# A decoder layer on one core: steps of the recurrence in another order, and the first round of attention

**Profile.** The page is one execution under the profiler, slowest core; times in us unless marked ns, Lnnn a source line. Parts: engine busy times, 40 slices in busy tenths (PEclk is TensorE's granted clock), DMA queues, the critical chain, the costliest instruction groups (busy, mean ns, idle before and its releaser), DMA issues. The chain is left out here.

```text
span 1915.6 us, 32761 instructions
## 1 busy us (share of the span) xinstructions
PE 1617.7 (84%) x9596; PEld 1040.1 (54%) x9597; DVE 1479.5 (77%) x2444; ACT 1097.1 (57%) x2470; POOL 1243.0 (65%) x920
## 2 busy tenths in 40 slices
PE   7787877778788777884578999998999999999997
PEld 5454544445454444452246666665677555555686
DVE  6899899999999999999856888887634444444488
ACT  5777777787778777775324555554422333333325
POOL 2988888899888888988756788883411333333300
PEclk9899999999899999987679999998999999999999
DMA  8645455444545544445246665443155222222262
GB/s 228 143 102 125 110 133 132 99 105 98 121 111 133 133 116 106 98 103 138 63 111 158 187 178 165 147 141 95 60 196 207 85 85 85 85 85 85 73 264 88
DMA packets 179287, 238.30 MB, mean 124 GB/s; under 512 B 24715, under 2 KB 115726, under 8 KB 177071
## 3 DMA queue, kind: packets, MB, share of 16 engines
q1 hardware_dynamic: 160606, 200.64, 40.6%
q0 software_dynamic: 9888, 27.80, 4.1%
q10 hardware_dynamic: 8656, 8.18, 1.5%
HBM read 172.15 MB, written 65.90 MB: 124 GB/s over the span
## 5 line engine op out<-in xcount | busy, mean ns | idle before, releaser
L709 DVE TENSOR_TENSOR_SCAN ps_h<-ps_h,inject 128x1024 f32<-128x1024 f32 x160 | 365.8, 2287 | 24.5 <-ACT ps_h L540 24.5
L370 POOL TENSOR_TENSOR inject<-common,bc_n 128x2048 f32<-128x2048 f32 x63 | 285.4, 4542 | 86.3 <-issue 65.4
L370 POOL TENSOR_TENSOR inject<-dx_n,bc_n 128x2048 f32<-128x2048 f32 x64 | 290.1, 4545 | 0.0
L540 ACT ACTIVATE ps_h<-delta_n,a_neg 128x256 f32<-128x256 f32 x512 | 213.1, 462 | 64.0 <-DVE hc L722 44.3
L1522 ACT ACTIVATE expT<-ps_t 128x512 f32<-128x512 f32 x256 | 148.8, 595 | 175.8 <-PE ps_t L2025 174.3
L540 ACT ACTIVATE ps_h<-common,a_neg 128x256 f32<-128x256 f32 x512 | 211.9, 463 | 45.2 <-DVE hc L722 35.1
L1673 DVE TENSOR_REDUCE neg_max<-ps_s 128x2 f32<-128x512 f32 x256 | 173.0, 680 | 83.1 <-PE ps_s L2014 80.9
L379 POOL TENSOR_TENSOR h_pool<-h_pool,bc_n 128x1024 f32<-128x1024 f32 x96 | 226.5, 2360 | 0.0
L709 DVE TENSOR_TENSOR_SCAN h_pool<-ps_h,inject 128x1024 f32<-128x1024 f32 x96 | 218.6, 2277 | 7.1 <-ACT ps_h L540 4.3
L2679 PE MATMUL ps_uh<-arena,s_xT 128*128 x440 | 210.3, 601 | 5.0 <-issue 4.9
L2383 POOL DMA_INDIRECT token_results<-common,e_y_row x82 | 80.1, 976 | 189.1 <-DVE common L2532 189.1
(11 more groups left out here) (338 smaller groups left out, 3523.7 us busy)
## 6 DMA issues: line engine op xcount, KB each, us to landing
common<-dup_rows SPq DMA_DIRECT2D x120, 256.0 KB, 6.0
bc_n<-bc_rows SPq DMA_DIRECT2D x64, 256.0 KB, 4.6
delta_n<-dup_rows SPq DMA_DIRECT2D x64, 256.0 KB, 4.6
dx_n<-dup_rows SPq DMA_DIRECT2D x64, 256.0 KB, 7.6
arena<-slot_rows SPq DMA_DIRECT2D x110, 136.0 KB, 2.1
arena<-token_results SPq DMA_DIRECT2D x8, 1536.0 KB, 18.5
dup_rows<-delta SPq DMA_DIRECT2D x32, 256.0 KB, 4.3
dup_rows<-dx SPq DMA_DIRECT2D x32, 256.0 KB, 4.5
```

Of the source, the lines that this page charges most:

```text
L370: nc.gpsimd.tensor_tensor(inject[:, at:at + 2, :, :], dx_n[c // 2][:, None, :, c % 2, :].to_broadcast([P, 2, JB, L]), bc_n[b % 2][:, 0, nq ...
L540: last = nc.scalar.activation(ps_h[k % 2][:, j, :], delta_n[c // 2][:, j, c % 2, :], ACT.Exp, scale=a_neg[:, c, nq, j:j + 1])
L709: nc.vector.tensor_tensor_scan(out.rearrange("p j t -> p (j t)"), ps_h[k % 2][:, :, :].rearrange("p j t -> p (j t)"), inject[:, k % RING, ...
```

**Old kernel.**

| what | before |
|---|---|
| time, median of 3 runs | 1912.72 us (1912.65 to 1913.75) |
| the profiled execution: time, span | 1917.45 us, 1915.6 us |
| granted TensorE clock, mean | 0.94 of full speed |
| PE, PEld busy | 1617.7 us (84%), 1040.1 us (54%) |
| DVE (VectorE) busy | 1479.5 us (77%) |
| ACT (ScalarE) busy | 1097.1 us (57%) |
| POOL (GpSimd) busy | 1243.0 us (65%) |

**Reference program.**

```python
def recurrence(resid):
    x = rms_norm(resid) * norm_w
    skip = x @ skip_w.T
    x = silu(causal_conv(x @ in_w.T) + conv_b)
    delta = softplus(x @ Wd1.T @ Wd2_w.T + Wd2_b)
    Bm, Cm = x @ WB.T, x @ WC.T
    # per row l:  h = exp(delta_l * A) * h + (delta_l * x_l) * B_l ;  y_l = h . C_l
    y = (scan(delta, x, Bm, Cm) + x * W_D) * silu(skip)
    return resid + y @ out_w.T

x = layernorm(x + recurrence(x))
Q, K, V = heads(rope(x) @ Wq.T + bq), heads(rope(ctx) @ Wk.T + bk), heads(ctx @ Wv.T + bv)
x = layernorm(x + softmax(Q @ K.T / sqrt(16)) @ V @ Wo.T + bo)
x = layernorm(x + experts(x) + shared_expert(x))
```

**Patch.** In the recurrence, ScalarE's copy of delta's first half stands ahead of the logarithm of the second half instead of behind it; VectorE's product with delta (`make_dx`) stays at its iterations. TensorE's output product stands at iteration 2 ahead of the sums instead of at iteration 3 behind them. VectorE's residual and its statistics stand together at iteration 4 (before: 5 and 6), the mean at 5 and the variance at 6 (before: 7 and 8); the later steps of the layernorm stay. At the recurrence's end, both halves of the first query's stack are loaded before the second query is saved; before, the second half was loaded first thing in attention's block. In attention, the third query's split on VectorE is spread over heads 4 to 6, behind the bias of V, and the turning of the normalised rows (`turn_x2`, `take_x2T`) is at head 13 instead of 12, in each round.

```diff
--- before.py
+++ after.py
@@ -337,7 +337,8 @@
                 stack(qk.Ks, c, qk.k_dram, K_ORDER)
             sp.wait_ge(s_decay, (B - 1) * ITERS + ITERS // 2)
             save_q(0)
-            stack(qk.Qs, 0, qk.q_dram, Q_ORDER)
+            for c in range(DC):
+                stack(qk.Qs, c, qk.q_dram, Q_ORDER)
             save_q(1)
 
         @block.gpsimd
@@ -606,12 +607,14 @@
                     take_db(b + 1)
                 if front and i in (5, 7):
                     softplus_exp(b + 1, (i - 5) // 2)
+                if front and i == 8:
+                    take_delta(b + 1, 0)
                 if front and i in (6, 8):
                     softplus_log(b + 1, (i - 6) // 2)
                 if tail and i == 7:
                     layernorm_root(b - 1)
-                if front and i in (8, 10):
-                    take_delta(b + 1, (i - 8) // 2)
+                if front and i == 10:
+                    take_delta(b + 1, 1)
                 if entry and i == 9:
                     norm_x(b + 2)
                 if entry and i == 11:
@@ -795,7 +798,8 @@
                 chain.close()
                 nc.vector.tensor_copy(part[:, :, 2, :], value).then_inc(done, 1)
 
-            rows = (residual, row_stats, row_mean, row_var, None, square_root, newton, row_scale, row_shift)
+            rows = {4: (residual, row_stats), 5: (row_mean,), 6: (row_var,), 10: (square_root,), 11: (newton,),
+                    12: (row_scale,), 13: (row_shift,)}
 
             make_dx(0, 0)
             refine(REST, 2)
@@ -812,8 +816,9 @@
                     gate(b if i > 2 else b - 1, i // NQ - 1 if i > 2 else EC - 1)
                 if not by_pool(k):
                     weigh(k)
-                if b > 0 and 5 <= i < 14 and rows[i - 5] is not None:
-                    rows[i - 5](b - 1)
+                if b > 0:
+                    for step in rows.get(i, ()):
+                        step(b - 1)
                 if b < B - 1 and i in (9, 11):
                     make_dx(b + 1, (i - 9) // 2)
                 if b == 0 and i == 15:
@@ -828,8 +833,8 @@
                 if n:
                     v.wait_ge(qk.q_made, n + 1)
                 split(q_rows[n], q_parts[n], 18 + 4 * (AHEAD + n), qk.q_split)
-            for step in rows:
-                if step is not None:
+            for steps in rows.values():
+                for step in steps:
                     step(B - 1)
 
         @block.tensor
@@ -1011,13 +1016,13 @@
             for k in range(B * ITERS):
                 b, i = divmod(k, ITERS)
                 front, entry, tail = b < B - 1, b < B - 2, b > 0
+                if tail and i == 2:
+                    project_out(b - 1)
                 sums(b, i)
                 if front and i in (0, 1):
                     conv(b + 1, i + 1)
                 if front and i == 1:
                     conv(b + 1, 3)
-                if tail and i == 3:
-                    project_out(b - 1)
                 if front and i == 4:
                     project_db(b + 1)
                 if front and i == 5:
@@ -1374,7 +1379,6 @@
             def stack_k(b, c):
                 stack(b, c, Ks, k_dram, k_saved, K_ORDER)
 
-            stack_q(0, 1)
             sp.wait_ge(pads_set, PADS)
             for q in range(2):
                 sp.dma_start(Ks[q][SR:SR + PARTS, :, :].rearrange("a h t -> a (h t)").rearrange("a (n t) -> a n t", t=P),
@@ -1618,7 +1622,7 @@
                         take_mask(b - 3)
                     if real(b + 1) and h == 11:
                         take_max(b + 1, 0)
-                    if real(b - 2) and h == 12:
+                    if real(b - 2) and h == 13:
                         take_x2T(b - 2)
                     if real(b - 1) and h == 13:
                         layernorm_root(b - 1)
@@ -1653,17 +1657,19 @@
                 nc.vector.memset(ones_bf[:, :], 1.0).then_inc(pads_set, 1)
                 nc.vector.memset(X[:, :, D + NE:XW], 0.0).then_inc(pads_set, 1)
 
-            def split_q(b):
-                v.wait_ge(q_made, b + 1)
-                if b >= 1:
-                    v.wait_ge(q_saved, 16 * b)
-                chain = Chain(v, pads_set, PADS, 4)
-                chain.link(nc.vector.tensor_copy(q_parts[:, :, 0, :], QT[:, :, :]))
-                chain.link(nc.vector.tensor_tensor(QT[:, :, :], QT[:, :, :], q_parts[:, :, 0, :], ALU.subtract))
-                chain.link(nc.vector.tensor_copy(q_parts[:, :, 1, :], QT[:, :, :]))
-                chain.link(nc.vector.tensor_tensor(QT[:, :, :], QT[:, :, :], q_parts[:, :, 1, :], ALU.subtract))
-                chain.close()
-                nc.vector.tensor_copy(q_parts[:, :, 2, :], QT[:, :, :]).then_inc(q_split, 1)
+            q_chain = Chain(v, pads_set, PADS, 4)
+
+            def split_q(b, step):
+                if step == 0:
+                    v.wait_ge(q_made, b + 1)
+                    if b >= 1:
+                        v.wait_ge(q_saved, 16 * b)
+                if step < PARTS - 1:
+                    q_chain.link(nc.vector.tensor_copy(q_parts[:, :, step, :], QT[:, :, :]))
+                    q_chain.link(nc.vector.tensor_tensor(QT[:, :, :], QT[:, :, :], q_parts[:, :, step, :], ALU.subtract))
+                else:
+                    q_chain.close()
+                    nc.vector.tensor_copy(q_parts[:, :, step, :], QT[:, :, :]).then_inc(q_split, 1)
 
             def row_max(b, h):
                 k = b * NH + h
@@ -1848,10 +1854,10 @@
                     if b == -1 and h == 10:
                         add_rope(2)
                     if b == 0 and h == 4:
-                        split_q(2)
-                    if b == 0 and h == 5:
                         v.wait_ge(late_got, LATE)
                         take_v(0)
+                    if b == 0 and 4 <= h < 4 + PARTS:
+                        split_q(2, h - 4)
                     if b == 0 and h == 7:
                         rope_q(3)
                     if b == 0 and h == 8:
```

**Forecast.** The prediction took VectorE to set the recurrence's pace, with TensorE's waits to gain in attention. Minus 21 us in the recurrence, 5 in attention's rounds and 2 in its first round made minus 28, to 1885 us, range 1868 to 1901.

**After the run.** New time over old: 0.9861, so faster.

The changed kernel took 1888.55 us (median; 1883.84 to 1891.01), the kernel before, beside it, 1913.24 us: a ratio of 0.9861, 95% interval 0.9834 to 0.9889. That is 24.7 us faster; the forecast was 28 us, to 1885 us, with a range of 1868 to 1901.

A forecast was written before the change was run, and what follows sets the result against it.

The forecast's parts named there:

- VectorE sets the recurrence's pace, and its waits are what can be gained: Recurrence: VectorE sets the pace with two idle places per batch element, about 35 us over 15 elements, 60% counted: minus 21.
- The copy of delta will be there when VectorE reaches dx: Recurrence: moved ahead of the logarithm, ScalarE's copy should end VectorE's wait before dx, 11.3 us in eleven elements.
- Residual and statistics fill the place ahead of the second-half scan: Recurrence: residual (0.68 us) and statistics (0.74 us) fall into VectorE's 1.30 us gap; such waits were 14.7 us in eleven elements.
- Attention, 5 us in the rounds and 2 in the first round: Attention: later x2 turning spares half of TensorE's 10.2 us wait, minus 5; shorter first-round waits for V and stacks, minus 2.
- The strongest way to slower: Recurrence: output product late at low TensorE clock, VectorE idle some 2 us per element, about 1930 us; chance of slower 0.06.
- The sum: Whole kernel: recurrence and attention gains together, minus 28 us, to 1885 us.
- the two places: Recurrence: VectorE's idle places per element, before the second-half scan (1.30 us) and before dx (1.13 us) in one element.
- The rival theory: Recurrence, posed with the experiments: delta's and dx's round trip sets the period; copy alone about 21 us, residual alone within 4.

**Why the prediction was right, and where it was not.**

The kernel became 24.7 us faster (1913.24 to 1888.55 us, ratio 0.9861, 0.9834 to 0.9889). The main cause is one line of ScalarE's program: the copy of delta's first half ahead of the second half's logarithm. With that alone moved the kernel took 1897.86 us against 1916.76 (ratio 0.9925, 0.9896 to 0.9954), and the recurrence lost 20.3 us from its second element's first gate to its last gate (809.7 to 789.4 us), as much as with the whole change (790.0). The rest is attention's part (the stacks loaded earlier, the third query's split spread out, the turning of x2 one head later): with that alone changed the kernel took 1905.11 us against 1916.76.

- *VectorE sets the recurrence's pace, and its waits are what can be gained.* Right. No engine's busy time changed by more than 2.6 us (VectorE 1479.5 and 1480.2 us), and with the copy alone moved VectorE's wait for delta, 15.8 us, is gone and its idle time in that stretch falls from 45.5 to 26.2 us.
- *The copy of delta will be there when VectorE reaches dx.* Right, and undervalued. The wait of 11.3 us in eleven elements, scaled to fifteen and cut to 60%, made about 9 us; the copy alone brought 14 us by the ratio (interval 9 to 20; 19 us between the medians) and 20 us in the recurrence's trace. The reason can be read in ScalarE's stream before: TensorE's sum for delta ended at 471.27 us, but the copy began at 474.67, behind a decay and three passes of a logarithm. TensorE waited 2.02 us for that logarithm, VectorE did not wait for it.
- *Residual and statistics fill the place ahead of the second-half scan, 60% of about 20 us.* This is the step that failed: the term, 12 us, came to nothing. They do fill the place (scans waited 19.5 us for decays before and 9.1 after), but on top of the earlier copy that brings no gain that can be measured: with product and residual put back, the kernel took 1890.19 us (1885.17 to 1895.7) and the whole change, beside it, 1891.14 (1888.6 to 1894.34). VectorE's idle time from the second element's first gate to the last was 26.2 us with the copy alone and 24.7 us with the whole change. By itself, without the earlier copy, this part gained 3 us (ratio 0.9984, 0.9971 to 0.9997), for VectorE then only waited longer for delta, 23.4 us instead of 15.8. With the earlier copy too, half of the elements became shorter than with the copy alone (53.0 to 53.5 us against 54.0 to 54.8) and most of the others longer (up to 56.0), so that gain and loss cancel.
- *What makes the longer elements.* In the traces they go with the projection of delta and B/C at a low TensorE clock: in one such element it took 3.46 us at a granted clock of 0.54, against 1.97 us, after a stretch of 2.4 us in which TensorE was busy for 0.59. The Trainium skill, page "TensorE: Matmul & The Clock Gate", section "What's actually happening", says that a clock gate sets the array's clock by how busy TensorE has been recently and halves it when TensorE is idle; the granted 0.54 and the two durations, a factor of 1.76 apart, agree with a halving for most of the projection. The wait ahead of the projection does not explain the long elements by itself: in two traces of the changed kernel, TensorE waited about 1.8 us there in 17 of 28 elements; in 12 of them the projection was slow and the element lasted 54.4 to 56.0 us, in 5 it took 1.97 us and the element lasted 53.3 to 54.8. Without that wait, none of 11 projections was slow, and these elements lasted 53.0 to 54.2 us. Why the clock fell in 12 of the 17 and not in the other 5 stays open, and in the kernel before it stayed at 1.00 through a stretch of 2.0 us with the same 0.59 us of work. No run changed the clock alone, so the low clock as the cause is read from the pairing, not shown by itself. Moving ScalarE's copy of that projection behind the next decay did not help (1891.37 us).
- *Attention, 5 us in the rounds and 2 in the first round.* Right in both, as far as the traces go. TensorE's wait for V, 10.2 us in thirteen rounds, is gone, and the rounds became 5.7 us shorter, about half, as counted. In the first round the waits for V (5.4 us) and for the query's stacks (3.8 us) are gone, while TensorE's wait at the head of the block grew from 6.0 to 8.9 us: the second query's save now stands behind twelve transfers instead of six, as forecast, and was issued 8.3 us behind the first one's instead of 5.2. The net was 3.0 us, not much more than traces of one order differ by. Attention's part alone measured 11 us (interval 7 to 15); no run took its three steps apart.
- *The strongest way to slower: the product too late for the residual.* It didn't happen: the residual waited 0.7 us at most for the product, 2.5 us in all. The low clock that this rival names did come, at the projection of delta and B/C.
- *The sum.* 28 us forecast, 24.7 measured. In the recurrence 21 were forecast and 21.1 came in the trace, but from one of the two places instead of from both. That this sum fits is luck in part: the term for delta was too small by about 11 us, the one for the scan too large by 12.

The rival theory, that delta and dx on their way through DRAM and GpSimd set the period, has the right numbers for both parts alone, but its mechanism is not what the trace shows: with the copy alone moved, VectorE was busy for 763.2 of 789.4 us, and nearly all of its listed waits (20.2 us) are for the decay ahead of its scan. What stood ahead of that decay in one element was ScalarE's own work, two table loads of 1.28 us each with the silu passes between them, and no transfer. The period stays between 54.0 and 54.8 us. No run moved these passes.

**What to carry to other kernels.**

When an engine in program order makes something that the busiest engine waits for, look at what stands directly ahead of it in that stream and whether that engine waits for it; one swap of this kind gave all of the recurrence's gain here, 20 of 20 us. Idle places on the same engine need not add up: with the one ahead of the scan filled alone, 15.4 us went there and 7.6 came back at the next, so each is to be tried alone and on top of the other. A piece moved ahead on one engine leaves a hole behind it (here 1.8 us of waiting instead of 1.5), and the hole can have a price where the next piece is on the way to the busiest engine.

**What the hardware showed that was not expected.**

The clock of TensorE fell at a place that the kernel before went through at full speed, with all 14 projections at 1.97 us: after 2.4 us with 0.59 us busy, 3.4 us were granted at 0.54, and eight fp32 matmuls took 3.46 us. Over the four traces with the output product ahead of the sums, the projection took 2.88 to 3.65 us in 16 of the 36 elements in which TensorE had just waited 1.80 to 1.86 us, and 1.97 in the other 20. The same order of instructions thus met the low clock in some elements and not in others.
